# Causal mask as a product on TensorE, maxima of two heads at once, outputs turned by groups of four heads

### What does this kernel compute?

```python
scores = jnp.einsum('bqhd,bkhd->bhqk', q, k) / jnp.sqrt(jnp.asarray(hd, h.dtype))
causal = jnp.tril(jnp.ones((S, S), bool))
scores = jnp.where(causal, scores, jnp.asarray(-1000000000.0, h.dtype))
a = jax.nn.softmax(scores, axis=-1)
out = jnp.einsum('bhqk,bkhd->bqhd', a, v).reshape(B, S, D)
return out @ Wo
```

### What does the change do?

For every batch below `BY_PRODUCT` (8, all of them), the score step adds the mask on the diagonal tile by a product of the bf16 identity with a bf16 triangle of -1e30 into the same accumulation, and VectorE takes the maxima of two heads in one reduction over the unmasked columns alone. A "turn" step turns one group of four heads for all four token tiles, in place of all groups for one token tile, and has a place of its own behind each group. `IN_SPREAD` is 2. An "unread" step is one product into the bank that the next small product will use, in place of two products that take a bank of the rotation. The places are new, among them that of the score step (0.25 in place of 0.1 of a slot).

```diff
@@ gated_attention, TensorE
+            pe.wait_ge(slotT_sb, 1)
+            unread(IN_SPREAD, 1)
@@ places
-IN_SLOT = {"weight": 0.05, "score": 0.1, "maximum": 0.25, "unit": 0.95}
-GATE_AT, SUM_AT, ADD_AT = 1.0, 1.01, 2.32
+IN_SLOT = {"weight": 0.05, "score": 0.25, "maximum": 0.25, "unit": 0.95}
+GATE_AT, SUM_AT, ADD_AT = 1.2, 0.91, 2.22
-SELECT_AT = (1.8, 4.0, 5.2, 5.51)
-VALUE_AT = (4.0, 6.5, 7.5, 7.5)
-OF_GROUP = {"keys": -12.05, "queries": -13.2, "shift": -4.1, "again": -3.35, "values": -7.65}
+SELECT_AT = (1.7, 5.0, 5.7, 6.21)
+VALUE_AT = (4.0, 6.7, 7.5, 7.5)
+OF_GROUP = {"keys": -12.05, "queries": -13.2, "shift": -4.1, "again": -3.35, "values": -5.6}
@@ OF_BATCH (OF_LAST in the same way)
-    ("turn", 0): 26.3, ("turn", 1): 27.7, ("turn", 2): 28.75, ("turn", 3): 29.8, ("attnT", 0): 30.55,
+    ("turn", 0): 8.6, ("turn", 1): 14.6, ("turn", 2): 23.95, ("turn", 3): 26.95, ("attnT", 0): 29.65,
...
@@ UNREAD_AT: 30 places of two products before, 65 places of one after
@@ TensorE
                 elif what == "unread":
-                    mm(into[:, :], identb[:, :], maskb[:, :], start=True, stop=True).then_inc(is_full(*step), 1)
-                    mm(into[:, :], identb[:, :], maskb[:, :], start=True, stop=True).then_inc(is_free(*step), 1)
+
+                    taker = next(later for later in order[place:] if later[0] in IN_TURN)
+                    if bank_of[taker][1]:
+                        pe.wait_ge(is_free(*taker), bank_of[taker][1])
+                    mm(bank(*taker)[:, :], identb[:, :], maskb[:, :], start=True, stop=True)
                 elif what == "turn":
-                    if n == 0:
-                        pe.wait_ge(s["oT_sb"], NG * b + NG)
-                    for g in range(NG):
-                        last = tr(into[:, P * g:P * g + P], oT[:, g, P * n:P * n + P], ident[:, :])
+
+                    pe.wait_ge(s["oT_sb"], NG * b + n + 1)
+                    for c in range(C):
+                        last = tr(into[:, P * c:P * c + P], oT[:, n, P * c:P * c + P], ident[:, :])
                     last.then_inc(is_full(*step), 1)
                 elif what == "attnT":
-                    for c in range(C):
-                        wait_free(pe, "turn", b, c)
+                    for g in range(NG):
+                        wait_free(pe, "turn", b, g)
                     for c in range(C):
                         last = tr(into[:, P * c:P * c + P], attn[:, c, :], ident[:, :])
                     last.then_inc(is_full(*step), 1)
@@ -1053,7 +1062,19 @@
                             row = R * (2 * p + j)
                             last = mm(scores_in(b, n)[:, j, HALF * i:HALF * i + keys],
                                       qT[row:row + SHIFT, u % 2, P * c:P * c + P], kT[row:row + SHIFT, g, 0:keys],
-                                      start=True, stop=True, tile_position=(row, 0))
+                                      start=(i == 0 or b >= BY_PRODUCT), stop=(b >= BY_PRODUCT),
+                                      tile_position=(row, 0))
+                    if b < BY_PRODUCT:
+                        tri = maskb[:, T - P:T]
+                        for j in range(2):
+                            if len(cs) == 2:
+
+                                at = scores_in(b, n)[:, j, :].rearrange("p (k t) -> p k t", t=P)[:, ::C - 1, :]
+                                last = mm(at, identb[:, :], tri.unsqueeze(1).broadcast_to([P, 2, P]), start=False,
+                                          stop=True)
+                            else:
+                                last = mm(scores_in(b, n)[:, j, P * cs[0]:P * cs[0] + P], identb[:, :], tri,
+                                          start=False, stop=True)
                     last.then_inc(s["s_ps"], 1)
                 elif what == "weight":
                     g, i = divmod(n, WEIGHT_STEPS)
@@ -1191,8 +1212,8 @@
                     act.wait_ge(s["pv_done"], C * (u + 1))
                     if u == 0:
                         act.wait_ge(s["rows_ready"], B - ROWS_EARLY)
-                    if n == 0 and b:
-                        wait_full(act, "turn", b - 1, C - 1)
+                    if b:
+                        wait_full(act, "turn", b - 1, n)
                     A(oT[:, n, :], psV[:, :], ACT.Copy).then_inc(s["oT_sb"], 1)
                 elif what == "weight":
                     g, i = divmod(n, WEIGHT_STEPS)
@@ -1293,6 +1314,12 @@
                     u = NG * b + g
                     cs, p = SCORES[i]
                     dve.wait_ge(s["s_ps"], SCORE_STEPS * u + i + 1)
+                    if b < BY_PRODUCT:
+                        for i, c in enumerate(cs):
+                            last = V.tensor_reduce(top[:, u % 2, c, 2 * p:2 * p + 2],
+                                                   scores_in(b, n)[:, :, HALF * i:HALF * i + P * (c + 1)], AX, ALU.max)
+                        last.then_inc(s["max_ready"], 1)
+                        continue
 
                     for i, c in enumerate(cs):
                         for j in range(2):
@@ -1309,10 +1336,12 @@
                                            op0=ALU.mult, op1=ALU.subtract).then_inc(s["shift_ready"], 1)
                 elif what == "turn":
                     wait_full(dve, "turn", b, n)
-                    src = bank("turn", b, n)[:, :].rearrange("p (h r) -> p h r", r=R)
-                    own(V.reciprocal(rden[:, n, :], src[:, :, MD]))
-                    V.tensor_tensor(attn[:, n, :].rearrange("p (h m) -> p h m", m=MD), src[:, :, 0:MD],
-                                    rden[:, n, :].unsqueeze(2).broadcast_to([P, MH, MD]),
+                    if b and n == 0:
+                        wait_full(dve, "attnT", b - 1, 0)
+                    src = bank("turn", b, n)[:, :].rearrange("p (c h r) -> p c h r", c=C, r=R)
+                    own(V.reciprocal(rden[:, n, :, :], src[:, :, :, MD]))
+                    V.tensor_tensor(attn[:, :, 4 * MD * n:4 * MD * n + 4 * MD].rearrange("p c (h m) -> p c h m", m=MD),
+                                    src[:, :, :, 0:MD], rden[:, n, :, :].unsqueeze(3).broadcast_to([P, C, 4, MD]),
                                     ALU.mult).then_inc(is_free("turn", b, n), 1)
                 elif what == "statistics":
                     wait_full(dve, "project", b, 0)
```

More of the change, by code:

```diff
@@ L42 @@
 ROUNDS_FROM = 6
-WARM, IN_GATE, IN_SELECT, IN_SOFTMAX, ROWS_EARLY = 7, 10, 5, 5, 2
+WARM, IN_GATE, IN_SELECT, IN_SPREAD, IN_SOFTMAX, ROWS_EARLY = 7, 10, 5, 2, 5, 2
 WEIGHTED = [slice(0, 10), slice(10, 16)]
@@ L287, in _, with unread @@
             gate_rows(B - 1)
-            def unread(count):
+            def unread(count, into=6):
                 for i in range(count):
-                    mm(bank[6][:, :], keep["identb"][:, :], keep["maskb"][:, :], start=True, stop=True)
+                    mm(bank[into][:, :], keep["identb"][:, :], keep["maskb"][:, :], start=True, stop=True)
             pe.wait_ge(masks, 1)
@@ L609 @@
 AHEAD = 10
-IN_SLOT = {"weight": 0.05, "score": 0.1, "maximum": 0.25, "unit": 0.95}
-GATE_AT, SUM_AT, ADD_AT = 1.0, 1.01, 2.32
+IN_SLOT = {"weight": 0.05, "score": 0.25, "maximum": 0.25, "unit": 0.95}
+GATE_AT, SUM_AT, ADD_AT = 1.2, 0.91, 2.22
 UNITS = {"usual": (13, 1.0, 3), 6: (13, 1.0, 3), 7: (14.5, 1.0, 4)}
-SELECT_AT = (1.8, 4.0, 5.2, 5.51)
-VALUE_AT = (4.0, 6.5, 7.5, 7.5)
-OF_GROUP = {"keys": -12.05, "queries": -13.2, "shift": -4.1, "again": -3.35, "values": -7.65}
+SELECT_AT = (1.7, 5.0, 5.7, 6.21)
+VALUE_AT = (4.0, 6.7, 7.5, 7.5)
+OF_GROUP = {"keys": -12.05, "queries": -13.2, "shift": -4.1, "again": -3.35, "values": -5.6}
 OF_BATCH = {
-    ("next", 0): -38.15, ("nextT", 0): -32.15, ("qkv", 0): -29.8, ("parts", 0): -29.59, ("qkv", 1): -28.6,
-    ("parts", 1): -28.59, ("qkv", 2): -27.65, ("parts", 2): -27.44, ("qkv", 3): -26.6, ("parts", 3): -26.39,
-    ("turn", 0): 26.3, ("turn", 1): 27.7, ("turn", 2): 28.75, ("turn", 3): 29.8, ("attnT", 0): 30.55,
-    ("project", 0): 31.25, ("statistics", 0): 31.26, ("moments", 0): 31.7, ("root", 0): 32.41, ("scale", 0): 33.25,
-    ("residuals", 0): 40.26, ("tokensT", 0): 35.05, ("split", 0): 35.81, ("logits", 0): 36.55, ("rank", 0): 36.61,
-    ("compare", 0): 36.7, ("combine", 0): 40.31, ("norm", 0): 64.85, ("norm root", 0): 65.26,
+    ("next", 0): -38.2, ("nextT", 0): -31.5, ("qkv", 0): -29.6, ("parts", 0): -29.59, ("qkv", 1): -29.6,
+    ("parts", 1): -29.59, ("qkv", 2): -27.3, ("parts", 2): -27.29, ("qkv", 3): -26.6, ("parts", 3): -26.59,
+    ("turn", 0): 8.6, ("turn", 1): 14.6, ("turn", 2): 23.95, ("turn", 3): 26.95, ("attnT", 0): 29.65,
+    ("project", 0): 30.8, ("statistics", 0): 30.96, ("moments", 0): 31.4, ("root", 0): 31.61, ("scale", 0): 32.6,
+    ("residuals", 0): 38.76, ("tokensT", 0): 35.7, ("split", 0): 36.86, ("logits", 0): 36.9, ("rank", 0): 36.46,
+    ("compare", 0): 37.75, ("combine", 0): 40.31, ("norm", 0): 64.85, ("norm root", 0): 65.76,
     ("result", 0): 67.1,
@@ L630 @@
```

(26 more changed lines are left out.)

### What did one profiled run look like?

One profiled execution on the slowest core, in us unless ns is written; L12 is line 12 of the kernel. 1 busy time (PEld: TensorE's weight loads), 2 busy tenths in 40 slices (PEclk: granted clock), 3 DMA queues, 4 the chain that ended last, 5 costly groups with the idle time before them and its releaser, 6 DMA issues.

```text
span 676.2 us, 14158 instructions
## 1 busy us (share of the span) xinstructions
PE 637.1 (94%) x5032; PEld 422.6 (62%) x5049; DVE 512.1 (76%) x1871; ACT 428.6 (63%) x779; POOL 251.3 (37%) x317
## 2 busy tenths in 40 slices
PE   7999897998899998999999999999999999999996
PEld 4576554454466775676666666766676667656875
DVE  3756969758788888588878888878887888863676
ACT  3663467477767667667576757675867666756343
POOL 8130432213333345135334533353334333543432
PEclk9999979699999998799999989998999999999999
DMA  8600000000000000000000000000000000000000
GB/s 308 204 18 17 1 0 2 1 1 1 1 1 2 1 1 1 17 1 1 2 16 1 1 2 16 1 1 2 16 2 2 1 17 1 1 1 16 1 17 16
DMA packets 10071, 12.15 MB, mean 18 GB/s; under 512 B 1609, under 2 KB 8210, under 8 KB 9746
## 3 DMA queue, kind: packets, MB, share of 16 engines
q1 hardware_dynamic: 9250, 11.25, 5.1%
q10 hardware_dynamic: 752, 0.01, 0.1%
HBM read 9.16 MB, written 2.10 MB: 17 GB/s over the span
## 4 chain that ended last, share of the span: by engine, by line
PE 67%; DVE 14%; ACT 4%; issue 2%; POOL 1%; DVEq 0%; ACTq 0%; POOLq 0%
PE turn L1033 16%; PE turn L1025 11%; PE psV L1083 11%; PE psW L1071 8%; DVE psS L1300 6%; PE turn L987 5%; PE psS L1054 3%; PE turn L977 3%; PE turn L995 2%; DVE late L1358 2%; ACT prob L1208 2%; PE turn L1017 1%; ACT X L1102 1%; PE turn L1006 1%; DVE top L1300 1%
## 5 line engine op out<-in xcount | busy, mean ns | idle before, releaser
L1300 DVE CUSTOM_DVE_ANT_0 psS<-psS,maskb 128x512 f32<-128x512 f32 (+2 forms) x498 | 232.3, 518 | 20.4 <-PE psS L1054 18.6
L1208 ACT ACTIVATE prob<-psW 128x1024 f32<-128x1024 f32 (+1 forms) x192 | 183.4, 955 | 98.8 <-PE psW L1071 98.0
L890 POOL TENSOR_SCALAR_AFFINE_SELECT prob<-prob 128x512 f32<-128x512 f32 x128 | 81.5, 646 | 258.2 <-ACT prob L1208 258.1
L1033 PE MATMUL turn<-wexp,late 128*128 128x128 f32 x1016 | 127.8, 279 | 0.7 <-DVE late L1358 0.7
L1358 DVE SCALAR_TENSOR_TENSOR late<-late,turn 128x512 f32<-128x512 f32 x128 | 87.5, 685 | 53.7 <-ACT late L1170 53.5
L1033 PEld LDWEIGHTS turn<-wexp,late 128*128 128x128 f32 x1016 | 119.1, 192 | 7.1 <-issue 4.2
L1170 ACT ACTIVATE late<-turn 128x512 f32<-128x512 f32 x128 | 76.3, 597 | 46.4 <-PE turn L1025 43.6
L1071 PE MATMUL psW<-qT,kT 26*128 26x256 f32 (+2 forms) x512 | 94.3, 405 | 6.1 <-ACT prob L1208 5.6
L898 POOL TENSOR_TENSOR late<-late 128x512 f32<-128x512 f32 x62 | 79.3, 1278 | 52.8 <-DVE late L1387 52.8
L1054 PE MATMUL psS<-kT,qT 24*128 24x256 f32 (+1 forms) x498 | 92.4, 408 | 6.6 <-DVE top L1300 5.2
L1083 PE MATMUL psV<-prob,va 128*32 128x512 f32 (+3 forms) x1024 | 93.1, 460 | 0.0
(11 more groups left out here) (275 smaller groups left out, 876.4 us busy)
## 6 DMA issues: line engine op xcount, KB each, us to landing
prob<-in_xT SPq DMA_DIRECT2D x4, 512.0 KB, 6.6
X<-in_x SPq DMA_DIRECT2D x1, 2048.0 KB, 16.3
out<-late SPq DMA_DIRECT2D x8, 256.0 KB, 2.3
prob<-in_wqkvT SPq DMA_DIRECT2D x1, 1024.0 KB
late<-in_w SPq DMA_DIRECT2D x1, 1024.0 KB, 10.1
prob<-in_wqkvT SPq DMA_DIRECT2D x2, 256.0 KB, 3.7
late<-in_woutT SPq DMA_DIRECT2D x1, 512.0 KB
oT<-base_rows SPq DMA_DIRECT2D x2, 256.0 KB, 3.8
```

Of the source, the lines that this page charges most:

```text
L890: pool.affine_select(out=blk, in_=blk, compare_op=ALU.is_ge, fill=0.0, base=0, pattern=[[0, 4], [1, P]], channel_multiplier=-1).then_inc(s ...
L1033: last = mm(into[:, D * c:D * c + D], hid[:, n % 2, k, P * c:P * c + P], wexp2[:, n, k, :], start=(k == 0), stop=(k == 1))
L1208: A(into, src, ACT.Exp).then_inc(s["exp_ready"], 1)
L1300: last = V.tensor_tensor_reduce(at, at, maskb[:, T - P * (c + 1):T], 1.0, BIG, ALU.add, ALU.max, top[:, u % 2, c, 2 * p + j:2 * p + j + 1])
```

### What were the times without the change?

| | before |
|---|---|
| time, median of 2 runs | 673.12 us (672.06 to 674.17) |
| profiled execution, own time / span | 678.08 us / 676.2 us |
| mean granted clock of TensorE | 0.967 |
| PE busy | 637.1 us (94%) |
| PEld busy | 422.6 us (62%) |
| DVE busy | 512.1 us (76%) |
| ACT busy | 428.6 us (63%) |
| POOL busy | 251.3 us (37%) |
| DVE, L1300: maxima with the mask, x512 (x498 on psS) | mean 518 ns, busy 238.5 us (232.3 on psS) |
| DVE, L1300: reads of the accumulator, x512 | mean 141 ns, busy 72.2 us |
| PE, L1054: score products of 256, 384, 512 columns | mean 331, 443, 523 ns |
| DVE, L1313 and L1314: turned outputs, x32 each | busy 8.1 and 9.3 us |
| chain that ended last, by engine | PE 67%, DVE 14%, ACT 4%, issue 2% |

### What happened to the run time?

Run time went up by 1.0%.

| | before | after |
|---|---|---|
| time, median | 672.41 us (14 runs) | 681.44 us (15 runs) |
| ratio of times, 95% interval | | 1.0105 (1.0069 to 1.014) |
| profiled execution, own time / span | 678.08 / 676.2 us | 679.18 / 677.3 us |
| mean granted clock in it | 0.967 | 0.986 |
| PE / PEld busy | 637.1 / 422.6 us | 641.9 / 433.3 us |

The kernel became slower by 1.05%, some 7 us. The ratio is taken over the fast runs alone, whose means are 672.6 and 679.6 us, while the medians, of all runs, lie 9 us apart. The two profiled executions are only 1.1 us apart, since the one of before had a lower clock than is usual for it (0.967 where its runs have 0.973 in the mean); the many runs decide.

The account below looks back on a forecast made before the run. TensorE was taken to bound the kernel from 190 us on; 30 us added by mask products against 35 us given back made 668 us, nearly a draw, with a range of 648 to 690 us.

Parts of the forecast that it names:

- TensorE bounds the kernel from 190 us on: From 190 us to the end TensorE is the limit, busy for 58.6 of 60 us from 310 us on.
- The mask products add 30 us to TensorE's path: 384 added mask products on TensorE, 0.1 us each, lengthen its path by 30 us, nearly all in the full stretch.
- the 8 of 38 us: Of 38 us for the 384 mask products, some 8 hide behind score products that last 331 to 523 ns.
- VectorE loses 90 us: Masked maxima (238 us) and accumulator reads (72 us) go, reductions of 217 us come: VectorE loses about 90 us.
- the chain's 47 us of maxima: In the chain of waits, masked maxima take 6% of the span and the reads behind them 1%, 47 us in all.
- 35 us are given back: Idle time before 190 us, clock, short stalls and a shorter way to the projection return 35 us against 30 added.
- 10 us of idle time before 190 us: Between 60 and 190 us TensorE regains about 10 of its 15 idle us.
- 10 us of clock: The granted clock, below full early (0.90 and 0.91 between 60 and 190 us), gives back about 10 us.
- 13 us of stalls in the tails of records: Short stalls covered by matmul records' tails give back 13 us, the shrunk share (29%) of the chain's 47 us on maxima.
- 2 us of a shorter way to the projection: At the end, the way from the last heads to the projection shortens by 2 us.
- The fillers are neutral: The filler products change from 60 to 65 and no longer hold a bank; no time was assigned to them.
- The way to the slow side: Whole-array mask products stop weight and score products overlapping: 49 us added, 25 given back, 697 us; slower had chance 0.25.

### Why was the prediction wrong?

The forecast was 668 us, a nearly even draw with a slight gain; the kernel took 681.44 us against 672.41, a ratio of 1.0105 (1.0069 to 1.014). The measured time lies inside the forecast range of 648 to 690 us and in its likeliest class, within 2%, but on the other side. The step that failed is the 35 us that were to be given back by a freed VectorE, idle time before 190 us, clock and a shorter tail: the relief alone gave 16.2 us, its gain in clock included. A cost that the prediction did not have, of the moved steps, came on top.

**The main cause.** Two things made the loss. The mask products cost TensorE more than the freed VectorE pays back: with the products left out of the changed kernel it took 662.69 us, 18.8 us less; the lighter maxima alone, put into the kernel before without any mask, made it 655.6 us from 671.77, 16.2 us less; and the mask and maxima together on the kernel before made it 675.17 us, a ratio of 1.0077 (1.0025 to 1.0129). The second: the new places of the token chain (the steps that turn the tokens, rank the experts and compare the ranks) put VectorE's compare ahead of the softmax shift that TensorE waits for: with these five places put back the changed kernel took 674.17 us, a ratio of 1.0011 (0.997 to 1.0052). The rest of the change (the other places, the turns by groups) gives something back: this last kernel is below the one with mask and maxima alone by 0.0066 in the ratio, though the intervals overlap, and at a like clock by 3 to 4 us (671.1 against 675.1 us at 0.986, 668.0 and 667.7 against 671.2 and 671.6 at 0.990). What in it helps was not tried.

How the loss divides depends on the clock. At 0.986 and 0.987 the spans are 664.5 us before, 675.1 and 673.5 with mask and maxima alone, 675.7 to 677.3 in the changed kernel: there mask and maxima make nearly all of the loss, some 10 of 12 us. Over all runs it looks smaller, since the kernel with mask and maxima alone ran at a higher clock than the one before (0.987 against 0.973 in the mean), and the changed one at 0.981.

**TensorE bounds the kernel from 190 us on: right.** It was busy for 58.5 of 60 us there after the change too, and so each added product lengthens the kernel.

**The mask products add 30 us to TensorE's path: the right term, too large.** Medians give 18.8 and 19.6 us in the new and the old order; runs at a like clock give 25 us at 0.977 (680.5 against 655.5 us) and 19 at 0.990 (671.4 against 652.5). Over 384 products that is 49 to 65 ns each, so more hides than the 8 of 38 us that the prediction took off. Where value products follow, a pair of 128 columns costs 0.22 us. The Trainium skill, page "TensorE: Matmul & The Clock Gate", section "Back-to-back issue gap", has about 81 ns for each product of 128 columns in a stream of loads and products; the trace has 110 ns here, two in 0.22 us, and only 45 to 65 ns each at the three places where whole-array products follow.

**VectorE loses 90 us: wrong.** The figure set the share, 29%, by which the chain's 47 us of maxima were to shrink (13 us of the 35). The reductions were sized well (3.3 us a set against 3.4), but the prediction added the 72 us of accumulator reads to what goes away. In the trace of the kernel before these reads hide:

```profile
388.36 0.56 DVE L1300 CUSTOM_DVE_ANT_0 psS<-psS,maskb 128x384 f32<-128x384 f32 x1
388.84 0.14 DVE L1300 DVE_READ_ACCUMULATOR2_ANT top<- 128x1 f32 x1
388.84 0.60 DVE L1300 CUSTOM_DVE_ANT_0 psS<-psS,maskb 128x384 f32<-128x384 f32 x1
389.35 0.14 DVE L1300 DVE_READ_ACCUMULATOR2_ANT top<- 128x1 f32 x1
389.35 0.69 DVE L1325 TENSOR_TENSOR tTl<-late,tTh 128x512 fp32r<-128x512 f32 x1
```

The read starts with the next instruction, and so two heads of 384 columns take 0.99 us from start to start, while the reduction that replaces them lasts 0.95 us, and 0.87 from start to start. VectorE's busy time fell by 27 us (512.1 to 485.4), and by 34 us with mask and maxima alone (477.7 us in its profile), not by 90.

**35 us are given back: wrong, and this is the step that turned the sign.** The sum was 10 us of idle time before 190 us, 10 us of clock, 13 us of stalls in the tails of records and 2 us of a shorter way to the projection. The lighter maxima alone were worth 16.2 us in all, the clock that came with them included, and 10 to 13 us at a like clock, where the three terms other than the clock had 25. TensorE's idle time between 60 and 190 us shrank by 2.4 us, not 10 (by 5.7 with mask and maxima alone in the old order). The clock did rise, from a mean of 0.973 in 13 runs of before to 0.981 in 16 of the changed kernel; the spans of before, 680 us at 0.956 and 664.5 us at 0.987, put that at an estimated 4 us. So at a like clock the changed kernel is 12 us longer than before, and 7 to 9 by ratio and medians. The 13 us of stalls and the 2 us of the shorter way were not measured by themselves.

**The new places cost nothing: unsaid, and wrong.** The prediction did not price the moved steps. TensorE's wait for the shift rose to 7.9 us between 190 and 610 us, from 4.9 before and 3.3 with mask and maxima alone; with the five places put back it was 1.0 us, and the kernel took 6.3 us less by the ratio. This is the second part of the miss.

**The fillers are neutral: right.** With the 60 old filler products the changed kernel took 678.59 us, a ratio of 1.0109.

**The way to the slow side** was said to be a loss of overlap between weight and score products. The trace shows them side by side as before (393.78 and 393.79 us). The slow side was reached with less: a price below the forecast, and half of the return.

### What carries over to other kernels?

Moving work from an engine with 25% idle time to the one that is full must be paid by waits that vanish, and not by the busy time that vanishes: here 27 us of VectorE's busy time went, at a price of 19 to 25 us on TensorE. Take the relief from start-to-start distances, since an instruction that starts together with the next one, as the reads of the accumulator did here, adds next to nothing. When the order of steps is changed along with it, look for short instructions on which the full engine waits once a round: a few small steps put ahead of one of them cost some 6 us here. And compare runs at a like clock beside the medians, but not instead of them, since a change can move the clock too.

### What did the runs show of the hardware?

The second instruction of the softmax shift, on 16 columns of VectorE, lasts 190 ns by its median. In the changed kernel it lasts 1.19 to 1.21 us in the six batches between 190 and 610 us where it starts within an addition of GpSimd, and it ends some 0.05 us after that addition (397.44 + 1.19 against 397.32 + 1.26). The Trainium skill, page "SBUF — State Buffer", section "SBUF: two separate sides", tells of a port pair that VectorE and GpSimd hold exclusively, for a whole instruction; the trace agrees for the shift's second instruction, which reads two tensors. The first reads one, on 16 columns, and was held too (1.04 us in place of 182 ns). One shift of the kernel before was not: it started at 94.57 us, 0.04 us behind an addition of GpSimd of 1.65 us, and lasted 0.21 us.

A bf16 product over the whole array adds to a score accumulation made by products on separate row groups, and the next products start 0.22 us later for two such products of 128 columns ahead of value products, and 0.09 to 0.13 us behind the start of the two where whole-array products follow.

The granted clock of one and the same kernel before ranged from 0.956 to 0.987 over its runs, with spans from 680 to 664.5 us: about 5 us for each 0.01. The kernels differ in it as well (means of 0.959 to 0.987), so differences of some microseconds between medians hold a share of clock.
